# Column tiles for a projection and a dense layer, and a TensorE loop that starts two batches earlier

## The diff under test

The projection's matmul per tile of 128 tokens becomes four matmuls of 32 tokens each, in the four column tiles of the array. The first dense layer's matmul per block becomes two, each for 64 of the 128 outputs. TensorE's loop starts at batch 2 instead of batch 4, in six passes instead of five. The semaphore X0_ready starts one higher, since a memset on VectorE now increments it, and every wait on it counts one more.

```diff
-                reach(pe, n_["X0_ready"], b - 4)
+                reach(pe, n_["X0_ready"], b - 3)
                 pe.wait_ge(xT_loaded[p], (half_b + 1) * 16)
                 for t in range(T):
-                    mm = pe.matmul(M[:, t * PROJ:(t + 1) * PROJ], xT_in[p][:, t * 128:(t + 1) * 128], w_proj[:, :],
-                                   start=True, stop=True)
+                    for c in range(4):
+                        at = t * 128 + 32 * c
+                        mm = pe.matmul(M[32 * c:32 * c + 32, t * PROJ:(t + 1) * PROJ], xT_in[p][:, at:at + 32], w_proj[:, :],
+                                       start=True, stop=True)
...
-                batches(pe, lambda b, p, half_b: attend(b, p, half_b, general), 2)
+                batches(pe, lambda b, p, half_b: attend(b, p, half_b, general))
...
-                        pe.wait_ge(n_["X0_ready"], (10, 12, BATCH, BATCH)[j])
-                    mm = pe.matmul(S[c][:, j % 2, :], cn_w1[:, :], block_of(X0 if first else X, h, j, enters_spread(u)),
-                                   start=True, stop=True)
+                        pe.wait_ge(n_["X0_ready"], 1 + (10, 12, BATCH, BATCH)[j])
+                    for half in range(2):
+                        rows = slice(64 * half, 64 * half + 64)
+                        mm = pe.matmul(S[c][rows, j % 2, :], cn_w1[:, rows], block_of(X0 if first else X, h, j, enters_spread(u)),
+                                       start=True, stop=True)
...
-            dve.memset(ln_eps[:, :], LN_EPS)
+            dve.memset(ln_eps[:, :], LN_EPS).then_inc(n_["X0_ready"], 1)
```

More of the change, by code:

```diff
@@ L359, in swap_first @@
                 to_low, to_high, of_low, of_high = Y[0:64, at], Y[64:128, at], X0[0:64, at], X0[64:128, at]
-                sp.wait_ge(n_["X0_ready"], count * 2)
+                sp.wait_ge(n_["X0_ready"], 1 + count * 2)
                 reach(sp, n_["first_Y_loaded"], (count - 1) * 32)
@@ L677, in turn_outputs @@
                     pe.wait_ge(n_["summed_done"], b)
-                    pe.wait_ge(n_["X0_ready"], b - 1)
+                    pe.wait_ge(n_["X0_ready"], b)
                 for r in range(R):
@@ L811, in spread_z @@
                     pe.wait_ge(n_["summed_done"], BATCH)
-                    pe.wait_ge(n_["X0_ready"], BATCH - 1)
+                    pe.wait_ge(n_["X0_ready"], 1 + BATCH - 1)
                 if u < 2:
@@ L884, in _ @@
             pe.wait_ge(n_["summed_done"], last_b)
-            pe.wait_ge(n_["X0_ready"], last_b - 1)
+            pe.wait_ge(n_["X0_ready"], 1 + last_b - 1)
             turn_x1(last_b - 1, MC)
@@ L1357, in sum_x1 @@
                 at = b * SEQ
-                reach_alone(dve, n_["X0_ready"], b + 1, n_["zeros_ready"])
+                reach_alone(dve, n_["X0_ready"], 1 + b + 1, n_["zeros_ready"])
                 dve.tensor_reduce(xsum[:, bass.ds(b, 1)], X0[:, bass.ds(at, SEQ)], AX.X, ALU.add).then_inc(n_["xsum_ready"], 1)
```

## The computation

```python
q, k, v, g = (x @ W.T for W in (Wq, Wk, Wv, Wg))      # 128, 32, 32, 32 columns: 16 query heads, 4 key/value heads of 8
v = v * sigmoid(g)
q, k = rotary(rms_norm(q)) * q_gain, rotary(rms_norm(k))
a1 = causal_attn(q1, k1, v1); a2 = causal_attn(q2, k2, v2)   # halves of each head
y = concat([a1 - lp * a2, a1 + lp * a2])
x = layernorm(x + y @ Wo.T)
gf = global_net(mean of x over the sequence)          # 128 -> 64 -> 32 -> 1
out = x
for _ in range(3):                                    # three cycles
    tf = sigmoid(gelu(gelu(gelu(out @ w1 + b1) @ w2 + b2) @ w3 + b3) @ w4 + b4)   # 128 -> 128 -> 64 -> 32 -> 1
    out = out + (0.1 + adaptive_range * (0.7 * gf + 0.3 * tf - 0.5) * 2) * twist(out)
x = layernorm(x + out)
```

## The kernel as it stood

| | before |
|---|---|
| time, median of 3 runs (lowest to highest) | 253.66 us (253.24 to 254.02) |
| the profiled execution's own time | 253.4 us |
| its span in the trace | 251.6 us |
| TensorE matmul busy | 231.0 us (92%), 4238 records |
| TensorE weight load busy | 126.0 us (50%), 4238 records |
| ScalarE busy | 217.5 us (86%) |
| VectorE busy | 210.3 us (84%) |
| GpSimd busy | 49.4 us (20%) |
| share of TensorE in the chain of waits | 76% |
| projection (L429) in that chain | 5% of the span |
| first dense layer (L776) in that chain | 9% of the span |
| mean granted TensorE clock | 0.988 of full speed |

### One profiled run, no edit

How to read it: one execution, slowest core, us unless ns; L and a number is a source line. 1 busy time by engine, 2 the same in 40 slices (tenths; PEclk the granted TensorE clock), 3 DMA queues, 4 the chain that set the end, 5 groups by cost and what they waited for, 6 DMA issues and landing times.

```text
span 251.6 us, 10812 instructions
## 1 busy us (share of the span) xinstructions
PE 231.0 (92%) x4238; PEld 126.0 (50%) x4238; DVE 210.3 (84%) x799; ACT 217.5 (86%) x316; POOL 49.4 (20%) x95
## 2 busy tenths in 40 slices
PE   6669999999989999999999999898989999998980
PEld 3333555655736557466465575464633322223970
DVE  3899998999998999999999999832634797999992
ACT  3486989999989999999999999898857779876884
POOL 8010120211311113112211131120110000000672
PEclk9997999999999999999999999999999999999997
DMA  5306164154573534515615514341201655570145
GB/s 120 93 1 87 44 149 114 42 128 89 124 101 93 125 88 120 125 35 136 146 38 125 140 49 104 90 103 16 73 0 44 143 109 128 125 167 3 42 126 167
DMA packets 58255, 23.60 MB, mean 94 GB/s; under 512 B 42960, under 2 KB 56176, under 8 KB 58224
## 3 DMA queue, kind: packets, MB, share of 16 engines
q1 hardware_dynamic: 57936, 23.16, 40.7%
q10 hardware_dynamic: 288, 0.02, 0.1%
HBM read 4.96 MB, written 2.10 MB: 28 GB/s over the span
## 4 chain that ended last, share of the span: by engine, by line
PE 76%; DVE 10%; ACT 5%; issue 4%; DMA 2%; POOL 0%; ACTq 0%; DVEq 0%
PE O L659 12%; PE O L646 11%; PE S L776 9%; PE M L429 5%; PE M L694 4%; PE S L527 4%; PE S L517 3%; PE M L680 3%; PE S L572 3%; PE S L548 3%; PE O L666 3%; PE S L817 3%; DMA qk<-parts 2%; PE S L786 2%; ACT h L1045 2%
## 5 line engine op out<-in xcount | busy, mean ns | idle before, releaser
L955 ACT ACTIVATE probs_late<-S 128x1024 f32<-128x1024 f32 x64 | 62.3, 1031 | 6.5 <-PE S L548 5.1
L955 ACT ACTIVATE probs_past<-S 128x1024 f32<-128x1024 f32 x64 | 62.2, 1031 | 0.2
L646 PE MATMUL O<-probs_past,values 128*32 128x512 f32 x256 | 35.0, 617 | 4.2 <-DVE qk L1258 2.2
L1636 POOL TENSOR_TENSOR mixed<-values,own 128x120 f32<-128x120 f32 x32 | 15.8, 514 | 91.2 <-DVE values L1265 91.2
L659 PE MATMUL O<-probs_late,mixed 128*32 128x128 f32 x512 | 26.5, 279 | 0.0
L1511 DVE SCALAR_TENSOR_TENSOR cY<-coup,ratio,Y 128x256 f32<-128x256 f32 x48 | 21.0, 480 | 5.8 <-ACT coup L1054 5.0
L659 PE MATMUL O<-probs_late,values 128*32 128x128 f32 x512 | 25.8, 273 | 0.0
L776 PE MATMUL S<-X,cn_w 128*128 128x512 f32 x48 | 25.0, 627 | 0.0
L429 PE MATMUL M<-w_proj,xT_in 128*128 128x224 f32 x64 | 18.0, 407 | 3.1 <-issue 3.1
L955 ACT ACTIVATE probs_middle<-S 128x1024 f32<-128x1024 f32 x16 | 16.9, 1054 | 0.0
L1045 ACT ACTIVATE h<-S,cn_b 128x1024 f32<-128x1024 f32 x12 | 13.4, 1114 | 2.9 <-PE S L776 2.5
(11 more groups left out here) (174 smaller groups left out, 527.0 us busy)
## 6 DMA issues: line engine op xcount, KB each, us to landing
Y<-X SPq DMA_DIRECT2D x48, 128.0 KB, 2.3
xT_in<-in_xT SPq DMA_DIRECT2D x16, 128.0 KB, 2.6
x_res<-in_x SPq DMA_DIRECT2D x16, 128.0 KB, 2.3
out<-result SPq DMA_DIRECT2D x16, 128.0 KB, 1.9
qk<-parts SPq DMA_TRANSPOSE x16, 4.1
future_in<-in_future SPq DMA_DIRECT2D x1, 176.0 KB, 3.0
w_o<-in_w_o SPq DMA_DIRECT2D x2, 64.0 KB, 2.7
cn_w<-in_cn_w SPq DMA_DIRECT2D x2, 64.0 KB, 2.1
```

What stands on the lines that cost most here:

```text
L646: mm = pe.matmul(O[32 * g:32 * g + 32, :], values[p][:, 0, g, s, at:at + 32], probs_past[:, s, g, :], start=m == 0, stop=False)
L955: act.activation(dst, S[TILE_BUFFER[n]][:, :, :], ACT.Exp).then_inc(exp_done[n], 1)
L1636: last = pool.tensor_tensor(mixed[p][:, :, :, :, at:at + OUTROW].rearrange("p k g s d -> p k (g s) d"), values[p][:, t, :, :, PAD:PAD + OU ...
```

## A guess before measuring

The prediction put the attention chain through TensorE, busy 10.01 of 10.02 us per batch, with ScalarE allowing only about 0.13 us less. It summed 253.66 - 1.2 (projection) - 0.6 (dense layer) to about 251.8 us, range 250.3 to 253.3.

## Measured

The edit saved 0.7% of the run time.

The changed kernel takes 251.78 us, the median of 12 runs (251.42 to 252.56). The kernel before took 253.47 us beside it (12 runs, 253.01 to 255.97). The ratio is 0.993, with a 95% interval of 0.9908 to 0.9953, so the change saves about 1.7 us.

What follows compares the result with a forecast made beforehand.

Steps and rivals of the forecast that it cites:

- the projection of a batch from 0.95 to 0.77 us: Attention loop: four sets of 224 columns at the weighting's rate take 0.77 us, an estimated 0.18 us less TensorE time per batch.
- 0.10 us of the 0.18 us: Attention loop: ScalarE's limit lets 0.10 us per batch through, over twelve batches 1.2 us.
- 0.15 us for each of four half cycles: Feed-forward: start-up of about 0.2 us goes in the first-layer block behind the second layer; 0.15 us counted each, 0.6 us.
- the earlier start of TensorE's loop: TensorE's attention loop, starting at batch 2: should give nothing by itself.
- the 0.76 us without an instruction: First pass of TensorE's loop: this gap was to move two batches earlier.
- The rival: TensorE's loop: instruction supply limits, 0.76 us stall in each of six passes, adding 3.8 us, 255.6 us; slower 0.09.

## Looking back

### Why the prediction was right in its sum, and where its steps missed

**The main cause is the projection in column tiles, worth 0.10 us in each batch.** The prediction took the projection of a batch from 0.95 to 0.77 us: the weighting just ahead of it, already in column tiles, takes 0.11 us for each set of four tiles and 128 columns. Measured: 0.76 us. With the projection alone changed, the kernel took 0.9959 of the time before (0.9933 to 0.9985), 1.0 us less, of the 1.7 us in all. The dense layer alone and the loop alone gave nothing clear of the noise, so for the other 0.7 us only traces speak.

The weight loads show what went away. Before, the projection's first weight load began at 99.56 us, 0.08 us before the weighting ahead of it ended. In the changed kernel, in the weighting's shape, it began at 98.24 us, 0.29 us before that end. A dense block behind the second layer shows the same: 0.07 us before the end of the work ahead when the shape changes, 0.50 us when it does not. The loads also became shorter, 136 instead of 189 ns for the dense layer; that fits the 0.05 us that the block behind another shape lost, but not the 0.20 us of the one behind its own. The Trainium skill, page "TensorEngine Tiling (Array Packing)", section "Key Properties", says that changing the tiling mode drains TensorE; by that rule the start-up of 0.2 us goes where the shape ahead is the same, and stays elsewhere. The trace agrees: 0.86 instead of 1.06 us for a dense block behind a layer of its shape, 1.01 us for one behind another shape.

**Only half of it comes through, as predicted, but not for the reason given.** The prediction let 0.10 us of the 0.18 us through because ScalarE, busy 9.89 of 10.02 us, had only 0.13 us to give. The number was met, 10.02 to 9.92 us, but by luck. A full ScalarE is not what stopped it: it idles 0.12 us of a batch after, as before. With half of the projection left out and one exponential, not far behind ScalarE's copy of O, cut to half (O is the PSUM tile into which a batch's weightings go), ScalarE was busy only 9.37 us, and a batch still took 9.92 us. TensorE does not stop it either: with half of the projection left out, 0.38 us, a batch stayed at 9.92 us, and the first weighting waited 0.41 us for that copy.

What holds it is a ring of waits over one batch. Its lines in the changed kernel:

```profile
96.69 0.40 PE L519 MATMUL S<-qk 32*128 32x512 bf16 x4
...
97.12 1.94 ACT L959 ACTIVATE probs_past<-S 128x1024 f32<-128x1024 f32 x2
98.95 0.60 ACT L965 ACTIVATE o_sb<-O 128x512 f32<-128x512 f32 x1
```

TensorE goes from the first weighting of a batch to the first scores of the next (89.73 to 97.09 us, 7.36 us), then ScalarE has two exponentials and the copy of O (97.12 to 99.55 us, 2.43 us), and two hand-overs take 0.13 us: 9.92 us, and the next first weighting starts at 99.65 us. The projection stands beside ScalarE's part, so it is outside the ring. Before, the projection made TensorE's side 0.1 us longer than the ring; now it is shorter. Cutting the exponential inside the ring to half brought a batch to 9.76 us (with half the projection left out as well), and the same cut outside it nothing.

The ring could be read before the change:

```profile
90.03 0.60 ACT L961 ACTIVATE o_sb<-O 128x512 f32<-128x512 f32 x1
...
90.83 1.06 PE L646 MATMUL O<-probs_past,values 128*32 128x512 f32 x8
```

ScalarE's copy of O ended at 90.63 us and the weighting that needs its place began at 90.83 us, 0.20 us later, where 0.1 us is the hand-over of the changed kernel. The prediction read busy shares in its stead. The Trainium skill, the same page, section "PSUM Bottleneck", warns that tiling speeds up TensorE but not the evacuation of PSUM, which here is the copy of O, the ring's last piece. The trace agrees, with 0.41 us of waiting for it where half the projection is left out.

**The dense layer.** The prediction counted 0.15 us for each of four half cycles, in the one block behind the second layer: 0.6 us. The traces show 0.22 us in each of three half cycles, nearly all in that block: 0.66 us. The fourth counted half cycle has other work ahead of that block and gained nothing. That the two products are nearly the same is luck. In time the gain was not shown: with the dense layer alone the ratio was 1.0002 (0.997 to 1.0034).

**The loop.** The prediction had the earlier start of TensorE's loop give nothing by itself, and that held: with the loop alone the ratio was 0.999 (0.996 to 1.0019). It also had the 0.76 us without an instruction, in the loop's first pass, move two batches earlier, and that step missed. With the loop alone the first pass lost 0.29 and 0.16 us and the last two batches 0.30 and 0.50 us, in no single gap; with only the dense layer changed, and the loop where it was, the first pass lost nothing. The gap is not a price of where the loop begins.

**The rival.** A stall of 0.76 us in each pass of the loop, for four times the projection's instructions, was not seen: with sixteen records for four, the batches of the later passes take 9.92 us.

### What to carry to other kernels

A small matmul that follows work in column tiles is worth cutting to the same tiles even where its streaming gets no shorter: here the start-up of 0.2 us went. Before pricing such a gain, walk one period as a ring, from a buffer's first write through its copy to its next first write, and compare its length with the period: here 9.92 against 10.02 us said that 0.10 us could come through, however fast the projection became. An engine that is 99% busy, as ScalarE was here, is not for that the one that holds the period; cutting work from it at two places, one in the ring and one outside, tells.

### What the runs showed that was not expected

TensorE loses time in pieces of 0.16 to 0.76 us a batch at places that differ between traces: 0.76 us in the first pass of the loop in the kernel before, 0.29 and 0.16 us there and 0.30 and 0.50 us in the last two batches with only the loop changed. The kernel before ranged from 251.84 to 255.52 us over 29 runs; whether these pieces make that range is not shown. The Trainium skill, page "Runtime: NRT & Kernel Launch", section "Instruction fetch mechanics", says that instructions come in blocks of 16 KiB and that a taken branch out of the blocks at hand stalls until its target is there. The queue for instructions moved 20 packets and 0.33 MB before and 17 and 0.28 MB after, which fits such blocks; that the lost time is such a stall, no run here shows.
